# Weighting the probabilities in one turn per group instead of three in an attention and linear-layer kernel

## The chip, the cores and the metric

The kernel runs on one core of a Trainium2 chip. The metric is the device time of one execution in microseconds (us), the median of three runs. One further execution was recorded by the hardware profiler; its rows are what the prediction is worked out from.

## The reference

Eight sequences of 512 rows and 128 features go through causal attention with 16 heads, a residual and a layer norm, then through a linear layer whose input and weight are quantised to 6-bit floats in blocks of 32, a residual and a layer norm.

```python
q_lat = (x @ Wq_down).reshape(b, t, H, L)            # likewise k_lat, v_lat; H=16, L=64
q = concat([q_lat @ Wq_up_c, rope(q_lat @ Wq_up_e)])  # 8 features per head, likewise k
v = v_lat @ Wv_up
scores = einsum('bhqd,bhkd->bhqk', q, k) * scale      # causal mask
att = softmax(scores)
y = einsum('bhqk,bhkd->bhqd', att, v).reshape(b, t, c) @ Wc
x = layernorm(x + y)
out = layernorm(x + mxquant(x) @ mxquant(weight).T + bias)
```

## The kernel before, in words

The work is cut into 32 groups: 8 batches (sequences) of 4 groups of 4 heads. It is a software pipeline written out by hand. Each engine runs the same loop, `step(b, par)` over batches, inside it `g` over the four groups, and inside that 11 slots `s` (0 to 10). I call the 11 slots of one group a step, and steps 0 to 3 are those with g = 0 to 3. Each engine takes its instructions strictly in the order written; semaphores tie the engines together.

In the step of group n three groups are in work:

- Group n+2, `query_scores` (line 536) on TensorE: scores with queries on the partitions, of which only the row maximum is wanted. A group is six tiles of two PSUM banks, in two buffers (`sq_ps`). A half of a tile is made in every slot, an even slot's half last in its slot, an odd slot's half first. Tile 3 is made in slots 6 and 7, so its first half stands right behind the turn of slot 6. VectorE takes each tile's maximum (`query_max`, line 875); TensorE may write a tile only once VectorE has taken the tile two before it.
- Group n, `key_scores` (line 567) on TensorE: one bank of scores with keys on the partitions in each of the slots 0 to 9, in two buffers (`sk_ps`). ScalarE turns each bank into exponentials in `probs` (line 773). The key matmul of slot u waits until exponential u-2 is done (line 572). ScalarE has other copies in between: the layer norms' outputs (lines 726 and 737, four each, in slots 0 to 3 of steps 1 and 2), the copy of the transposed maxima `maxT` (line 718, slot 4 of each step), `xqT`, `yT`, `r_sb`.
- Group n-1, `weigh_values` (line 591) on TensorE: probabilities times values into `o_ps`. A turn takes, for its key blocks, one matmul per head; the four heads go to four strips of 32 output columns. These matmuls are float32, and each shows as two instructions. Before the change there are three turns: slot 0 (key block 0, 512 queries), slot 3 (block 1, 384 queries), slot 6 (blocks 3 and 2, 128 and 256 queries). The table `turns` (line 588) holds them and `cleared` (line 589) the wait on GpSimd. In all there are 16 matmuls and 1280 columns per head in a group.

GpSimd clears the part above the diagonal in `probs`: lines 1167 in slots 4 and 8 of the group's own step, lines 1176 and 1180 in slot 1 of the step after. Slot 6 needs all four, slots 0 and 3 only the first two. At each step's start GpSimd also splits the maxima in three bf16 parts (lines 1150 to 1158); TensorE transposes them in slot 3 (`mT`, line 508, right behind the turn of slot 3), ScalarE copies them, and SyncE writes them into `q_stack` by a DMA for the next step's keys.

One PSUM bank, `misc`, serves fourteen small uses per batch, in a fixed order (line 61): projections of the next sequences, transposes, the output projection (`attn`, slot 5 of step 1), the linear layer (`ffn`, slot 5 of step 0), each run by TensorE behind the turn of its slot.

The last turn of a group signals `o_ready`. ScalarE waits for it at slot 7 of steps 0 and 2, to copy `o_ps` out (line 767). VectorE's other work lies mostly in slots 6 and 7 of steps 0 and 1 (residual and statistics), in slots 4, 6, 8 and 9 of step 2 and in slots 2, 4 and 7 of step 3 (quantisation).

Of the kernel before, what the change touches and what calls it, by code (L numbers as in the profile page):

```python
# [126 lines left out]
def reached(eng, sem, count):  # L127

    if not isinstance(count, int) or count > 0:
        eng.wait_ge(sem, count)  # L130
# [14 lines left out]
def build(nc, x, xT_dram, downT, up, wc, ffn_w, ffn_b, rotary, out):  # L145
    with ExitStack() as ctx:
# [297 lines left out]
        def _(pe):  # L444

            pe.wait_ge(zeros_set, 2)
            for _ in range(WARM):
                pe.matmul(o_ps[:], ident_bf[:], ident_bf[:].unsqueeze(1).to_broadcast([P, T // P, P]),
                          start=True, stop=True)
# [3 lines left out]
            for i, loaded in enumerate((w_loaded["q"], w_loaded["k"])):  # L453
                pe.wait_ge(loaded, 16)
                up_i = up_sb[:, i * w:(i + 1) * w].rearrange("p (k d h) -> p k d h", k=3, h=2)
                for pair in range(H // 2):
                    mm = pe.matmul(cer[:, :, i, :, 2 * pair:2 * pair + 2],
                                   w_downT[:, i, pair * P:(pair + 1) * P], up_i,
                                   start=True, stop=True, skip_group_check=True)
            mm.then_inc(w_fused, 1)  # L460
            pe.wait_ge(w_fused_sb, 1)
            for i in range(2):
# [5 lines left out]
                if i == 0:  # L468
                    pe.wait_ge(w_loaded["v"], 16)
                    for pair in range(H // 2):  # L470
                        mm = pe.matmul(o_ps[:, 2 * DH * pair:2 * DH * (pair + 1)],
                                       w_downT[:, 2, pair * P:(pair + 1) * P], up_sb[:, 2 * w:],
                                       start=True, stop=True, skip_group_check=True)
# [3 lines left out]
            for t in range(TB):  # L477
                mm = pe.matmul(o_ps[:, t * C:(t + 1) * C], xT[0][:, t * P:(t + 1) * P], w_v[:],
                               start=True, stop=True)
# [105 lines left out]
                mm.then_inc(sk_ready, 1)  # L585


            turns = {0: [(0, 0, 512)], 3: [(1, 128, 512)], 6: [(3, 384, 512), (2, 256, 512)]}
            cleared = {0: 2, 3: 2, 6: 4}

            def weigh_values(n, g, s, b, par):


                if s == 0:
                    if g % 2 == 0:
                        reached(pe, o_taken, 2 * b + g // 2)
                    if g == 0:
                        pe.wait_ge(bank_taken["v"], b + 1)
                pe.wait_ge(diag_cleared, 4 * n + cleared[s])
                pr = probs[g % 2]  # L600
                for kb, q0, q1 in turns[s]:
                    for j in range(HG):
                        if kb == 2:
                            p_t = pr[:, HG, 2 * P * j:2 * P * (j + 1)]
                        else:
                            col = (0, T - P, None, T)[kb]
                            p_t = pr[:, j, col + q0:col + q1]
                        mm = pe.matmul(o_ps[VW * j:VW * (j + 1), q0:q1], v_aug[par][:, kb, HG * g + j, :],  # L608
                                       p_t, start=(s == 0 and g % 2 == 0), stop=(s == 6 and g % 2 == 1),
                                       skip_group_check=True)  # L610
                if s == 6:
                    mm.then_inc(o_ready, 1)

            def first_half(s):
# [2 lines left out]
            def step(b, par):  # L617
                for g in range(GROUPS):
                    n = GROUPS * b + g
                    for s in range(SLOTS):  # L620

                        q_args = (n + 2, g, s, b + (g >= 2), par if g < 2 else 1 - par)
                        if is_group(n + 2) and not first_half(s):
                            query_scores(*q_args)
                        if is_group(n) and s < KTILES:
                            key_scores(n, g, s, par)
                        if is_group(n - 1) and s in turns:
                            weigh_values(n - 1, (g - 1) % GROUPS, s, b if g else b - 1, par if g else 1 - par)
                        for i, (ug, us, what) in enumerate(misc_uses()):
                            if (ug, us) == (g, s) and use_happens(what, b, g):  # L630
                                use_misc(i, b, par)
                        if is_group(n + 2) and first_half(s):
                            query_scores(*q_args)
# [698 lines left out]
```

## Time and profile before

| | us |
|---|---|
| median of 3 runs | 420.32 (417.88 to 421.53) |
| the profiled execution | 421.97 |
| its span, first to last instruction | 420.4 |
| TensorE busy (share of the span) | 365.5 (87%) |
| VectorE busy | 318.1 (76%) |
| ScalarE busy | 250.1 (59%) |
| GpSimd busy | 232.2 (55%) |

The profile names the engines PE (TensorE), DVE (VectorE), ACT (ScalarE), POOL (GpSimd) and SP (SyncE). In rows of the timeline the columns are start, duration, engine, line, operation, output and input, the count of merged instructions, and in brackets the idle time before it with what ended it. A matmul's duration includes the time until its result is there, so successive matmuls overlap: what one costs TensorE is read from start to start.

### The profile page before, as it was taken

To read this page: it belongs to the slowest core of one execution; us is meant where nothing else is said; L and a number is where in the kernel's file an instruction comes from. 1 tells how busy PE (TensorE), PEld (TensorE's weight loads), DVE (VectorE), ACT (ScalarE), POOL (GpSimd) and SP (SyncE) were. 2 spreads that over 40 slices of the span, in tenths; PEclk is the share of its full clock that TensorE was granted. 3 is DMA by queue.
4 is the path that set the end of the run, shared out by engine and by line. 5 is a ranking of instruction groups with operands and counts; after the bars stand their busy time and mean duration, and the time that the engine had idled before them with its cause. 6 is when DMAs were issued, how large, how long until landed. Compare 5 with 4: busy or idle time off the path is not lost.

```text
span 420.4 us, 8130 instructions
## 1 busy us (share of the span) xinstructions
PE 365.5 (87%) x2859; PEld 188.8 (45%) x2859; DVE 318.1 (76%) x531; ACT 250.1 (59%) x497; POOL 232.2 (55%) x411
## 2 busy tenths in 40 slices
PE   7916997999989999899989998999899999987603
PEld 5413443445544554455445543554445445532302
DVE  3555774667798888978897889788988797856484
ACT  1220174776776678567857786677667666768300
POOL 9700133534377648664876477745785448446561
PEclk9755598999999999999999999999999999999965
DMA  8178347414741375236523654166405700001000
GB/s 242 44 176 187 99 95 182 106 52 94 182 105 53 78 177 131 60 88 151 123 61 88 159 113 101 53 161 142 103 27 141 164 28 26 4 4 51 2 25 25
DMA packets 31704, 40.99 MB, mean 98 GB/s; under 512 B 4128, under 2 KB 28064, under 8 KB 29504
## 3 DMA queue, kind: packets, MB, share of 16 engines
q1 hardware_dynamic: 30832, 39.69, 39.2%
q10 hardware_dynamic: 832, 0.79, 0.8%
q8 instruction: 23, 0.38, 0.4%
q14 instruction: 17, 0.14, 0.1%
HBM read 25.40 MB, written 14.68 MB: 95 GB/s over the span
## 4 chain that ended last, share of the span: by engine, by line
PE 53%; DVE 18%; POOL 10%; issue 6%; DMA 6%; ACT 5%; ACTq 1%; POOLq 0%; SPq 0%; DVEq 0%
PE o_ps L608 12%; PE sq_ps L558 11%; PE sk_ps L583 10%; DVE neg_max L875 9%; PE sq_ps L562 4%; PE misc L500 4%; DMA q_stack<-maxT 3%; POOL r_odd L1233 2%; POOL r_odd L1229 2%; ACT probs L773 2%; PE misc L532 2%; ACT x L737 2%; DVE t_q L968 1%; PE misc L523 1%; DMA k_rows<-e_parts 1%
## 5 line engine op out<-in xcount | busy, mean ns | idle before, releaser
L875 DVE TENSOR_REDUCE neg_max<-sq_ps 128x2 f32<-128x1024 f32 (+2 forms) x192 | 195.2, 1038 | 57.9 <-PE sq_ps L562 56.6
L773 ACT ACTIVATE probs<-sk_ps 128x512 f32<-128x512 f32 x320 | 183.3, 595 | 70.2 <-PE sk_ps L583 66.4
L558 PE MATMUL sq_ps<-k_stack,q_stack 72*128 72x512 bf16 (+3 forms) x512 | 119.4, 314 | 10.8 <-DVE neg_max L875 7.0
L583 PE MATMUL sk_ps<-q_stack,k_stack 128*128 128x512 bf16 (+3 forms) x512 | 116.5, 302 | 8.0 <-ACT probs L773 4.6
L1167 POOL TENSOR_SCALAR_AFFINE_SELECT probs<-probs 128x512 f32<-128x512 f32 x64 | 42.1, 658 | 94.8 <-ACT probs L773 94.8
L608 PE MATMUL o_ps<-probs,v_aug 128*32 128x512 f32 (+3 forms) x1024 | 89.7, 445 | 3.4 <-POOL probs L1180 3.0
L562 PE MATMUL sq_ps<-neg_mask,ident_bf 128*128 128x128 bf16 (+2 forms) x352 | 89.0, 253 | 0.0
L558 PEld LDWEIGHTS sq_ps<-k_stack,q_stack 72*128 72x128 bf16 x512 | 47.0, 100 | 75.8 <-issue 30.5
L583 PEld LDWEIGHTS sk_ps<-q_stack,k_stack 128*128 128x128 bf16 x512 | 42.5, 98 | 50.0 <-ACT probs L773 19.0
L1117 POOL TENSOR_SCALAR max_parts<-neg_max 128x16 bf16<-128x16 f32 x32 | 6.6, 207 | 59.5 <-DVE neg_max L875 59.5
L562 PEld LDWEIGHTS sq_ps<-neg_mask,ident_bf 128*128 128x128 bf16 x352 | 35.7, 101 | 5.6 <-issue 0.3
L608 PEld LDWEIGHTS o_ps<-probs,v_aug 128*32 128x32 f32 x1024 | 22.1, 108 | 29.3 <-issue 18.6
L1176 POOL TENSOR_SCALAR_AFFINE_SELECT probs<-probs 128x512 f32<-128x512 f32 x32 | 23.6, 738 | 0.0
L718 ACT ACTIVATE maxT<-misc 48x128 bf16<-48x128 bf16 x32 | 8.6, 268 | 22.2 <-PE misc L508 22.2
L1180 POOL TENSOR_SCALAR_AFFINE_SELECT probs<-probs 128x512 f32<-128x512 f32 x32 | 20.8, 651 | 0.0
L500 PE MATMUL misc<-xT,w_cer 128*128 128x512 f32 x36 | 19.5, 622 | 0.0
L726 ACT ACTIVATE out_sb<-r,shift,rstd 128x128 f32<-128x128 f32 x28 | 13.4, 487 | 9.5 <-POOL shift L1134 9.5
L737 ACT ACTIVATE x<-r,shift,rstd 128x128 f32<-128x128 f32 x28 | 13.6, 486 | 4.6 <-POOL shift L1134 4.6
L1124 POOL TENSOR_TENSOR rstd<-var_eps,neg_half 128x4 f32<-128x4 f32 x14 | 14.3, 1018 | 1.2
L798 DVE BATCH_NORM_STATS2 stats<-r 128x6 f32<-128x128 f32 x56 | 12.2, 280 | 0.5
L767 ACT ACTIVATE o_sb<-o_ps 128x512 f32<-128x512 f32 x16 | 9.6, 598 | 4.4 <-PE o_ps L608 3.7
L508 PEld LDWEIGHTS misc<-ident_bf,max_parts 128*48 128x48 bf16 x32 | 3.2, 99 | 19.8 <-issue 19.8
(153 smaller groups left out, 425.8 us busy)
## 6 DMA issues: line engine op xcount, KB each, us to landing
k_stack<-k_rows SPq DMA_DIRECT2D x15, 576.0 KB
q_stack<-q_rows SPq DMA_DIRECT2D x45, 192.0 KB
k_rows<-c_parts SPq DMA_DIRECT2D x24, 192.0 KB, 3.3
k_rows<-e_parts SPq DMA_DIRECT2D x21, 192.0 KB, 3.2
xT<-in_xT_dram SPq DMA_DIRECT2D x8, 256.0 KB, 2.9
x_res<-in_x_dram SPq DMA_DIRECT2D x8, 256.0 KB, 3.0
out_dram<-out_sb SPq DMA_DIRECT2D x7, 256.0 KB, 3.7
probs<-in_downT_dram SPq DMA_DIRECT2D x3, 512.0 KB, 5.3
```

Source lines behind the costliest of these rows:

```text
L500: mm = pe.matmul(misc[:], w_cer[:, kind, :], xT[par][:], start=True, stop=True)
L558: pe.matmul(bank[:, i * width:(i + 1) * width], q[0:STACK, h, qb * P:(qb + 1) * P], k[0:STACK, h, 0:width], start=(i == 0), stop=False, sk ...
L562: mm = pe.matmul(diag, ident_bf[:], neg_mask[:, 0:nh, :], start=False, stop=True, skip_group_check=True)
L583: mm = pe.matmul(ps_t[:, col:col + T - kb * P], k[:, h, kb * P:(kb + 1) * P], q[:, h, kb * P:T], start=True, stop=True, skip_group_check=True)
L608: mm = pe.matmul(o_ps[VW * j:VW * (j + 1), q0:q1], v_aug[par][:, kb, HG * g + j, :], p_t, start=(s == 0 and g % 2 == 0), stop=(s == 6 and ...
L737: ins = nc.scalar.activation(x1[:, t, :], r1[:, t, :], ACT.Identity, bias=shift[0][:, t:t + 1], scale=rstd[0][:, t:t + 1])
L773: nc.scalar.activation(probs[g % 2][:, s // 2, half:half + T], sk_ps[s % 2][:], ACT.Exp, scale=SCALE).then_inc(exp_ready, 1)
L875: nc.vector.tensor_reduce(dst, src, AX.X, ALU.max, negate=True).then_inc(sq_taken, 1)
L1124: nc.gpsimd.tensor_tensor(rstd[i][:], var_eps[i][:], neg_half[:], ALU.pow) \
L1167: nc.gpsimd.affine_select(out=d, in_=d, compare_op=ALU.is_ge, fill=0.0, base=0, pattern=[[0, 2], [0, 2], [1, P]], channel_multiplier=-1) \
L1176: nc.gpsimd.affine_select(out=d, in_=d, compare_op=ALU.is_ge, fill=0.0, base=0, pattern=[[0, HG], [1, P]], channel_multiplier=-1) \
L1180: nc.gpsimd.affine_select(out=d, in_=d, compare_op=ALU.is_ge, fill=0.0, base=0, pattern=[[0, HG], [1, P]], channel_multiplier=-1) \
```

## The change

All four key blocks of a group are weighed in slot 6. The turns of slots 0 and 3 are gone; the waits that stood at slot 0 (on `o_taken` and on the copy of the values) move to slot 6 with them. The matmuls, their sizes and their order by key block within the turn of slot 6 (0, 1, 3, 2) are otherwise the same.

```diff
-            turns = {0: [(0, 0, 512)], 3: [(1, 128, 512)], 6: [(3, 384, 512), (2, 256, 512)]}
-            cleared = {0: 2, 3: 2, 6: 4}
+            turns = {6: [(0, 0, 512), (1, 128, 512), (3, 384, 512), (2, 256, 512)]}
+            cleared = {6: 4}
...
-                if s == 0:
+                if s == min(turns):
...
-                                       p_t, start=(s == 0 and g % 2 == 0), stop=(s == 6 and g % 2 == 1),
+                                       p_t, start=(kb == 0 and g % 2 == 0), stop=(kb == 2 and g % 2 == 1),
...
-                if s == 6:
+                if s == max(turns):
                     mm.then_inc(o_ready, 1)
```

## Rows read from the trace of the kernel before

**Rows 1.** The page, busy time, share and instructions of each engine

```profile
PE 365.5 (87%) x2859; PEld 188.8 (45%) x2859; DVE 318.1 (76%) x531; ACT 250.1 (59%) x497; POOL 232.2 (55%) x411
```

**Rows 2.** The waits: who waited for whom, us in total, times, longest

```profile
ACT probs L773 <- PE sk_ps L583: 66.4, 87, 5.1
DVE neg_max L875 <- PE sq_ps L562: 56.6, 59, 4.3
```

**Rows 3.** Windows, steps 0 to 3 of a batch: length, busy us of the engines, clock, DMA

```profile
178.80:189.90 11.10, 11.10 (x95) 6.27 (x94) 8.52 (x18) 7.26 (x14) 7.33 (x14) 1.00 0.33 82
189.90:200.60 10.70, 10.70 (x91) 5.88 (x90) 8.63 (x20) 8.09 (x18) 4.53 (x12) 1.00 0.69 161
200.60:211.40 10.80, 10.42 (x87) 4.91 (x87) 9.37 (x13) 9.27 (x20) 9.22 (x15) 1.00 0.57 128
211.40:222.70 11.30, 9.92 (x85) 4.95 (x84) 11.17 (x15) 6.84 (x15) 7.66 (x12) 1.00 0.23 57
```

**Rows 4.** Windows, the whole batch after it

```profile
222.70:266.60 43.90, 42.13 (x351) 22.01 (x350) 37.69 (x62) 31.47 (x64) 28.75 (x50) 1.00 0.48 114
```

**Rows 5.** Timeline of PE, step 1

```profile
189.60 0.38 PE L583 MATMUL sk_ps<-q_stack,k_stack 128*128 128x512 bf16 x1
189.91 1.06 PE L608 MATMUL o_ps<-probs,v_aug 128*32 128x512 f32 x8
190.91 0.39 PE L558 MATMUL sq_ps<-k_stack,q_stack 72*128 72x512 bf16 x1
...
193.10 0.85 PE L608 MATMUL o_ps<-probs,v_aug 128*32 128x384 f32 x8
193.88 0.24 PE L508 MATMUL misc<-ident_bf,max_parts 128*48 128x128 bf16 x1
...
194.94 0.38 PE L583 MATMUL sk_ps<-q_stack,k_stack 128*128 128x384 bf16 x2
...
196.42 0.86 PE L608 MATMUL o_ps<-probs,v_aug 128*32 128x128 f32 x16
197.21 0.39 PE L558 MATMUL sq_ps<-k_stack,q_stack 72*128 72x512 bf16 x1
```

**Rows 6.** Timeline of ACT, step 1

```profile
194.10 0.60 ACT L773 ACTIVATE probs<-sk_ps 128x512 f32<-128x512 f32 x1
194.58 0.27 ACT L718 ACTIVATE maxT<-misc 48x128 bf16<-48x128 bf16 x1
194.74 1.22 ACT L773 ACTIVATE probs<-sk_ps 128x512 f32<-128x512 f32 x2
```

**Rows 7.** Timeline of PE and ACT, step 0

```profile
181.29 0.59 ACT L763 ACTIVATE xqT<-misc 128x512 f32<-128x512 f32 x1
...
182.96 0.39 PE L583 MATMUL sk_ps<-q_stack,k_stack 128*128 128x512 bf16 x1
183.19 0.38 PE L558 MATMUL sq_ps<-k_stack,q_stack 72*128 72x256 bf16 x2
```

**Rows 8.** Timeline of ACT, PE and DVE, step 2

```profile
205.90 1.74 ACT L773 ACTIVATE probs<-sk_ps 128x512 f32<-128x512 f32 x3
...
206.86 0.86 PE L608 MATMUL o_ps<-probs,v_aug 128*32 128x128 f32 x16
...
208.57 1.22 DVE L875 TENSOR_REDUCE neg_max<-sq_ps 128x2 f32<-128x1024 f32 x1
```

**Rows 9.** Timeline of PE and DVE, step 3

```profile
218.01 0.86 PE L608 MATMUL o_ps<-probs,v_aug 128*32 128x128 f32 x16 [0.50 <-POOL probs L1180]
...
219.79 0.38 PE L558 MATMUL sq_ps<-k_stack,q_stack 72*128 72x512 bf16 x1
...
220.69 2.68 DVE L875 TENSOR_REDUCE neg_max<-sq_ps 128x2 f32<-128x1024 f32 x3
```

**Rows 10.** Timeline of PE, the start of step 2 of the first batch

```profile
70.14 0.39 PE L583 MATMUL sk_ps<-q_stack,k_stack 128*128 128x512 bf16 x1 [2.36 <-DMA q_stack<-maxT]
70.46 1.91 PE L608 MATMUL o_ps<-probs,v_aug 128*32 128x512 f32 x8
```

## The prediction

> **What bounds the kernel now.** I read the page first. TensorE is busy for 87% of the span, VectorE for 76% [rows 1], so at first sight TensorE is the bound, and whatever spares TensorE time should help. But the waits say that the other engines wait for it in long pieces: ScalarE for key scores 66.4 us in 87 waits, VectorE for score tiles 56.6 us in 59 [rows 2]. So I went to windows that cut one batch in its four steps. In steps 0 and 1 TensorE has no idle time (11.10 of 11.10, 10.70 of 10.70 us). In step 2 it is 10.42 of 10.80, with ScalarE at 9.27 and VectorE at 9.37. In step 3 VectorE is the bound, 11.17 of 11.30 us, and TensorE has 9.92 [rows 3]. The next batch has the same sums and the same 43.90 us [rows 4], so one batch can be followed instruction by instruction, and this is the pattern for the others.
>
> What matters is where in a step the TensorE time lies. TensorE takes its work in order, and only two banks of key scores and two tiles of query scores can lie between it and the others. A turn on TensorE is a stretch in which neither ScalarE nor VectorE gets anything new.
>
> **What the change saves on TensorE.** The columns don't change. From start to start the turn of 512 columns costs 1.00 us (189.91 to 190.91), that of 384 costs 0.78 (193.10 to 193.88), that of 128 + 256 costs 0.79 (196.42 to 197.21) [rows 5]. The first two differ by 128 columns and 0.22 us, 0.0017 us per column, which leaves 0.12 to 0.14 us per turn beyond its columns. The third turn has two key blocks and costs what 384 columns in one block cost, so changing the block inside a turn is free. The key matmul ahead of a turn is followed after 0.31 us (189.60 to 189.91) [rows 5], ahead of a query matmul after 0.23 (182.96 to 183.19) [rows 7], so going in costs 0.08. One turn of 1280 columns is then 1280 x 0.0017 + 0.13 = 2.3 us. Three turns cost 2.57 + 3 x 0.08 = 2.81, one costs 2.38: TensorE is spared about 0.43 us per group, 14 us over 32 groups. Bounds: nothing, and all three differences at their largest, 0.5 us, 16 us.
>
> The Trainium skill says the same in kind: in "TensorEngine Tiling (Array Packing)", Key Properties, changing the tiling mode drains TensorE, while tiles of one mode run beside each other. The rows agree, with 0.08 us going in and 0.13 coming out. By this rule alone the change is a gain, the first rival below.
>
> **What the move costs.** In slots 0 and 3, 1.00 + 0.78 + 2 x 0.08 = 1.94 us of TensorE time are taken out. The turn of slot 6 becomes 2.3 - 0.8 = 1.5 us longer. What a step gains or loses is 1.5 us less the time by which TensorE now comes earlier to slot 6. Only if that were the full 1.94 us would the saving appear. I ask for each kind of step what is late next.
>
> Step 1. ScalarE has the four layer-norm outputs and the yT copy beside exponentials 0 to 5 here. From 194.10 exponential 3, the maxT copy and exponentials 4 and 5 run without a gap up to 195.96 [rows 6]. Key matmul 5 must wait for exponential 3 (end 194.70), and before the change it starts at 194.94, from where it takes 1.48 us to the turn at 196.42 (the projection `attn` and key matmul 6 lie between) [rows 5]. The chain on ScalarE before that starts with a layer-norm output that waits on GpSimd, and has only about 0.1 us of idle time, so exponential 3 ends at 194.6 at the earliest and TensorE reaches the turn at about 196.1, 0.3 us earlier than before. The first half of this step was paced by ScalarE all along, and the turns of slots 0 and 3 lay in its shadow. Loss 1.5 - 0.3 = 1.2 us. Behind the turn ScalarE has to wait, since it has caught up its two banks.
>
> Step 2. The same with the four outputs of the first layer norm. Exponentials 4, 5 and 6 run end to end from 205.90 [rows 8]. Key matmul 6 needs exponential 4, which ended at about 206.5; some 0.3 us of idle time before it can go. That gives the turn at about 206.5 to 206.6 instead of 206.86: loss 1.2 us. VectorE takes tile 3 at 208.57; its data had been there at 207.65 (start of the next query half behind the turn) + 0.8 = 208.4, so 0.1 to 0.2 us of the loss is hidden, and 1.1 reach VectorE. From there it is nearly without idle time until the next step's tile 3 [rows 3], so it hands the lateness on.
>
> Step 3. The turn already waits for GpSimd's last clearing, 0.50 us, at 218.01 [rows 9]. TensorE may come earlier, but the turn can't start earlier, as GpSimd is paced by VectorE's maxima of the step before. So the turn ends 1.5 us later, and with it tile 3: TensorE writes its first half at 219.79, VectorE starts on it at 220.69 where 220.5 was possible [rows 9]. VectorE, the bound of this step, gets it 1.3 us later. Loss 1.3 us.
>
> Step 0. The turn of slot 3 stood ahead of the mT transpose and key matmul 4, which started at 182.96 [rows 7]; without the turns that could be 181.0. But key matmul 4 needs exponential 2, which stands behind the xqT copy (181.29 before, at best 1.1 us earlier now), so it ends at about 181.6 to 181.7. TensorE stalls there for 0.6 us, and comes 1.94 - 0.6 = 1.3 us earlier to slot 6. Loss 0.2 us. VectorE has the residual and the statistics to do while the long turn runs, which covers its wait.
>
> The wait on the maxima's transpose in slot 3 now comes 1.9 us sooner and may have to wait for GpSimd's splitting; it is contained in the stalls above, and the DMA behind it has most of a step before its data is needed. The waits on `o_taken` and the values' copy move to a later slot, where what they wait for is long done: 0. SyncE's queue is ordered as before and its transfers are not held back by a turn: 0. ScalarE's `o_ps` copy in slot 7 of steps 0 and 2 comes right behind the turn as before.
>
> **Sum.** A full batch: 0.2 + 1.2 + 1.1 + 1.3 = 3.8 us on 43.9. The conditions in the code tell which steps have the load that makes the loss: step 0 seven times (7 x 0.2 = 1.4); step 1 six times (out_sb is written from the third batch on; 7.2); step 2 seven times (7.7); step 3 six times with query scores (7.8), and once without, for which I take 0.3. The four early steps without that load, the first batch's 1 to 3 and the second's step 1, gain their 0.43 us, and the first batch's also because a turn at the low clock leaves it (1.91 us at 70.46 after a wait of 2.36 us [rows 10]): I take -2 in all. The last turn (group 31) stands behind GpSimd's clearing and the linear layer, 0. Sum 1.4 + 7.2 + 7.7 + 8.1 - 2 = 22.4 us. The profiled execution took 421.97, 1.65 above the median of 420.32, so 444.4 by it and **442.7** against the median. Range of this case: half the losses for steps that adapt to the new order, to 1.4 times: 430 to 453.
>
> **Rivals.**
> (A) TensorE is the bound in the sense of its busy share, and the others catch up within the step. For it: steps 0 and 1 with no idle time on TensorE [rows 3], and the drain. Against it: ScalarE's gapless run at the same place [rows 6]. It gives -14 us: 406.
> (B) The stalls fill up with the saving: each of steps 0 to 2 breaks even because the tiles and banks made early cover the turn, and only step 3 loses. Then 7 x 1.3 - 23 x 0.43 = -1 us: 419. For it: ScalarE is busy for only 7.26 and 8.09 us of steps 0 and 1 [rows 3].
> (C) Nothing of the first half is gained: each of 31 steps pays 1.5 us less its 0.2 of slack on VectorE: +40 us, 460. It would also be so if TensorE's longer waits brought its clock down from the 1.00 that it holds in all four steps [rows 3]; the one place where it fell followed a wait of 2.36 us [rows 10], and the new waits are below 1 us.
>
> The forecast is on the slow side; A is the case of the other sign, decided by whether TensorE comes to slot 6 more than 1.5 us earlier in steps 1 and 2.
>
> **How the numbers follow.** Forecast 0.73, A 0.11, B 0.08, C 0.08. Faster by over 1% is A, 0.11; within 1% (about what a measurement here can tell) is B, 0.08; slower is the forecast and C, 0.81. The forecast's own range leaves out part of its 0.73, so I widen it towards C and a little down: 428 to 456.
>
> **What would show it.** In the changed profile: line 608 in one turn of 32 instructions, 2.3 us from its start to the next query matmul; its start per step moved up by about 1.3, 0.3, 0.3 and 0 us relative to the other engines' pace; a full batch of 47 to 48 us; ScalarE's waits on key scores well above 66 us and VectorE's on query scores well above 57, both right behind the turn; TensorE's waits on exponentials at key matmuls 3 to 6 of steps 1 and 2; VectorE idle over 1 us before tile 3 of step 3. Wrong it would be if a batch takes less than 43.9 us, or if ScalarE finishes exponential 3 of step 1 earlier than now.

## The result, and the profile after

The changed kernel takes 456.8 us (median of 4 runs, 452.14 to 458.89) against 420.88: ratio 1.083, interval 1.079 to 1.088. It is slower, as forecast, but by more than forecast: the median lies 14.1 us above the 442.7 of the forecast, 0.8 us above its range (428 to 456) and 3.2 us below the 460 of rival C. The profiled execution took 452.14 us, 30.2 more than that of before.

The page, and the waits that answer to [rows 1, 2]:

```profile
PE 373.8 (83%) x2859; PEld 200.9 (45%) x2859; DVE 319.7 (71%) x531; ACT 244.9 (54%) x497; POOL 230.6 (51%) x411
```

```profile
DVE neg_max L875 <- PE sq_ps L562: 77.5, 83, 3.3
ACT probs L773 <- PE sk_ps L583: 75.6, 96, 5.1
```

TensorE is busy for 8 us more although it has two changes of mode less in every group, and both VectorE (77.5 us) and ScalarE (75.6 us) wait longer for it. The first is a hint that its clock was lower somewhere. The same batch in windows, for [rows 3]; these are cut at the first key matmul of each step, those of [rows 3] about 0.3 us behind it, at the turn of slot 0:

```profile
183.80:195.00 11.20, 10.90 (x95) 6.49 (x94) 8.93 (x17) 7.44 (x15) 7.40 (x13) 1.00 0.38 96
195.00:206.90 11.90, 10.73 (x93) 6.06 (x91) 8.50 (x20) 7.62 (x17) 4.63 (x13) 1.00 0.69 164
206.90:218.40 11.50, 10.00 (x83) 5.04 (x83) 9.01 (x13) 9.24 (x20) 8.99 (x15) 1.00 0.48 102
218.40:231.40 13.00, 11.05 (x86) 5.94 (x85) 11.49 (x15) 6.40 (x14) 7.45 (x12) 0.87 0.18 50
```

The last row has a clock of 0.87: in step 3 TensorE ran at its lower level for a part. No full batch of the kernel before shows that.

From the timelines I took for each step its length (from the start of the key matmul of slot 0 to the next one) and the time from there to the start of the turn in slot 6:

| step | before: turn, length | after: turn, length | turn earlier by | longer by | forecast |
|---|---|---|---|---|---|
| 0 | 6.82, 11.09 | 5.46, 11.21 | 1.36 | 0.12 | 0.2 |
| 1 | 6.82, 10.73 | 6.41, 11.83 | 0.41 | 1.10 | 1.2 |
| 2 | 6.53, 10.74 | 6.31, 11.54 | 0.22 | 0.80 | 1.1 |
| 3 | 6.94, 11.34 | 7.25, 13.02 | -0.31 | 1.68 | 1.3 |
| batch | 43.90 | 47.60 | | 3.70 | 3.8 |

Step 1 on TensorE, for [rows 5]: the start of the step, the wait ahead of mT, the turn, what follows it, and the start of the next step.

```profile
195.04 0.38 PE L583 MATMUL sk_ps<-q_stack,k_stack 128*128 128x512 bf16 x1
...
198.69 0.22 PE L508 MATMUL misc<-ident_bf,max_parts 128*48 128x128 bf16 x1 [0.55 <-ACT yT L760]
...
201.45 2.36 PE L608 MATMUL o_ps<-probs,v_aug 128*32 128x512 f32 x32
203.74 0.39 PE L558 MATMUL sq_ps<-k_stack,q_stack 72*128 72x512 bf16 x1
...
206.87 0.38 PE L583 MATMUL sk_ps<-q_stack,k_stack 128*128 128x512 bf16 x1
```

The merged turn takes 2.29 us from start to start (201.45 to 203.74), where three took 2.57; the estimate was 2.3. But it starts only 0.41 us earlier in its step. ScalarE in the same place, for [rows 6]:

```profile
199.30 0.60 ACT L773 ACTIVATE probs<-sk_ps 128x512 f32<-128x512 f32 x1
199.77 0.27 ACT L718 ACTIVATE maxT<-misc 48x128 bf16<-48x128 bf16 x1
199.93 1.07 ACT L773 ACTIVATE probs<-sk_ps 128x512 f32<-128x512 f32 x2
```

Again exponential 3, the maxT copy and exponentials 4 and 5 run without a gap. ScalarE sets the pace of the first half, turns or none; experiment 4 tests this. Behind the turn it is ScalarE that waits, 2.57 us for the key scores of slot 7:

```profile
204.72 0.60 ACT L773 ACTIVATE probs<-sk_ps 128x512 f32<-128x512 f32 x1 [2.57 <-PE sk_ps L583]
```

Step 2 loses 0.80 us in its length, although its turn comes only 0.22 us earlier and is 1.50 us longer. The missing 0.5 us had been waits at the end of the step, before the query scores of slot 10 and, for the larger part (0.34 of 0.49 us from start to start), before the next key matmul. These are their rows in the kernel before:

```profile
209.84 0.40 PE L558 MATMUL sq_ps<-k_stack,q_stack 72*128 72x128 bf16 x4 [0.17 <-DVE neg_max L875]
...
211.07 0.38 PE L583 MATMUL sk_ps<-q_stack,k_stack 128*128 128x512 bf16 x1 [0.17 <-ACT probs L773]
```

VectorE does get tile 3 of step 2 1.13 us later in its step (9.37 us after the step's start instead of 8.24), and it takes part of that with it into step 3:

```profile
216.24 1.23 DVE L875 TENSOR_REDUCE neg_max<-sq_ps 128x2 f32<-128x1024 f32 x1 [1.27 <-PE sq_ps L562]
```

Step 3, for [rows 9], on TensorE, GpSimd and VectorE:

```profile
218.41 0.38 PE L583 MATMUL sk_ps<-q_stack,k_stack 128*128 128x512 bf16 x1
220.69 0.39 PE L558 MATMUL sq_ps<-k_stack,q_stack 72*128 72x512 bf16 x1 [1.90 <-DVE neg_max L875]
...
225.66 2.36 PE L608 MATMUL o_ps<-probs,v_aug 128*32 128x512 f32 x32
...
224.88 0.63 POOL L1180 TENSOR_SCALAR_AFFINE_SELECT probs<-probs 128x512 f32<-128x512 f32 x1
...
229.70 2.69 DVE L875 TENSOR_REDUCE neg_max<-sq_ps 128x2 f32<-128x1024 f32 x3 [1.36 <-PE sq_ps L562]
```

TensorE waits 1.90 us for VectorE's tile 4 of the group before (it was 0.68, since the turn of slot 0 had filled 1 us of it). Then the turn starts at 225.66, 0.15 us after GpSimd's last clearing ends (225.51), and VectorE, the bound of this step, stands still for 1.36 us ahead of tile 3. From tile 3 of step 2 to tile 3 of step 3 VectorE takes 13.46 us (216.24 to 229.70), before 12.12 (208.57 to 220.69, [rows 8, 9]): step 3 by itself costs 1.34 us, and the rest of its 1.68 came over from step 2. The clock in the same stretch, in windows of 2 us (the number before the last two is the granted clock):

```profile
218.00:220.00 2.00, 0.79 (x6) 0.40 (x4) 1.97 (x4) 1.14 (x3) 1.15 (x1) 1.00 0.92 212
220.00:222.00 2.00, 1.31 (x7) 0.72 (x8) 1.97 (x6) 0.08 (x1) 0.42 (x2) 0.81 0.02 5
222.00:224.00 2.00, 2.00 (x9) 0.90 (x8) 2.00 (x3) 1.38 (x3) 1.76 (x4) 0.50 0.00 0
224.00:226.00 2.00, 2.00 (x14) 1.12 (x16) 2.00 (x4) 1.49 (x5) 2.00 (x3) 0.84 0.00 1
226.00:228.00 2.00, 2.00 (x33) 0.90 (x25) 1.89 (x3) 0.57 (x2) 1.79 (x2) 1.00 0.02 5
```

It falls to 0.50 (the 1.2 GHz level) right behind the wait. This comes back in step 3 of every full batch.

Where the 30.2 us of the profiled execution lie, by the starts of the steps: the first batch's steps 1 to 3 and the start -1.2; the second batch +2.8; four full batches +16.4, of which 1.6 are one longer stretch of low clock; the seventh +5.2; the last batch's steps 0 and 1 +1.1; and the rest +5.9 (steps 2 and 3 without query scores, where ScalarE stands still behind the one turn for 2.39 and 2.02 us, and the last turn, 2.99 us, of which a part ran at the low clock).

### The profile page after: what moved, and what is told of

It reads as the page before. It is cut to its first block, busy times and chain, and to the rows that moved or that the text cites. A ratio compares the mean times of both kernels' runs of the same rounds, so it can differ in the third digit from the quotient of the medians.

```text
span 450.6 us, 8130 instructions
## 1 busy us (share of the span) xinstructions
PE 373.8 (83%) x2859; PEld 200.9 (45%) x2859; DVE 319.7 (71%) x531; ACT 244.9 (54%) x497; POOL 230.6 (51%) x411
## 4 chain that ended last, share of the span: by engine, by line
PE 53%; ACT 15%; POOL 9%; DVE 9%; issue 7%; DMA 5%; SPq 1%; ACTq 1%; POOLq 0%; DVEq 0%
PE o_ps L608 16%; PE sq_ps L558 11%; PE sk_ps L583 11%; ACT probs L773 10%; DVE neg_max L875 5%; PE sq_ps L562 4%; POOL rstd L1124 3%; DMA k_rows<-e_parts 2%; POOL probs L1167 2%; PE misc L532 2%; PE misc L503 2%; DMA q_stack<-maxT 2%; PE misc L523 1%; ACT x L737 1%; ACT out_sb L726 1%
## 5 line engine op out<-in xcount | busy, mean ns | idle before, releaser
L875 DVE TENSOR_REDUCE neg_max<-sq_ps 128x2 f32<-128x1024 f32 (+2 forms) x192 | 195.7, 1041 | 78.2 <-PE sq_ps L562 77.5
L773 ACT ACTIVATE probs<-sk_ps 128x512 f32<-128x512 f32 x320 | 182.5, 594 | 77.3 <-PE sk_ps L583 75.6
L558 PE MATMUL sq_ps<-k_stack,q_stack 72*128 72x512 bf16 (+3 forms) x512 | 123.7, 322 | 18.6 <-DVE neg_max L875 15.4
L583 PE MATMUL sk_ps<-q_stack,k_stack 128*128 128x512 bf16 (+3 forms) x512 | 123.6, 317 | 15.7 <-ACT probs L773 12.7
L1167 POOL TENSOR_SCALAR_AFFINE_SELECT probs<-probs 128x512 f32<-128x512 f32 x64 | 40.8, 637 | 124.3 <-ACT probs L773 124.3
L562 PE MATMUL sq_ps<-neg_mask,ident_bf 128*128 128x128 bf16 (+2 forms) x352 | 91.1, 259 | 0.0
L558 PEld LDWEIGHTS sq_ps<-k_stack,q_stack 72*128 72x128 bf16 x512 | 48.2, 103 | 69.4 <-issue 29.1
L608 PE MATMUL o_ps<-probs,v_aug 128*32 128x512 f32 (+3 forms) x1024 | 78.0, 446 | 1.2 <-POOL probs L1180 1.2
L608 PEld LDWEIGHTS o_ps<-probs,v_aug 128*32 128x32 f32 x1024 | 29.7, 111 | 43.8 <-issue 41.9
L562 PEld LDWEIGHTS sq_ps<-neg_mask,ident_bf 128*128 128x128 bf16 x352 | 36.7, 104 | 7.3 <-issue 1.9
L1176 POOL TENSOR_SCALAR_AFFINE_SELECT probs<-probs 128x512 f32<-128x512 f32 x32 | 23.5, 735 | 0.0
L1180 POOL TENSOR_SCALAR_AFFINE_SELECT probs<-probs 128x512 f32<-128x512 f32 x32 | 20.7, 647 | 0.0
L671 ACT ACTIVATE v_aug<-misc 128x256 f32<-128x256 f32 x14 | 4.6, 381 | 20.6 <-PE misc L503 20.6
```

The source lines that it names most:

```text
L558: pe.matmul(bank[:, i * width:(i + 1) * width], q[0:STACK, h, qb * P:(qb + 1) * P], k[0:STACK, h, 0:width], start=(i == 0), stop=False, sk ...
L562: mm = pe.matmul(diag, ident_bf[:], neg_mask[:, 0:nh, :], start=False, stop=True, skip_group_check=True)
L583: mm = pe.matmul(ps_t[:, col:col + T - kb * P], k[:, h, kb * P:(kb + 1) * P], q[:, h, kb * P:T], start=True, stop=True, skip_group_check=True)
L773: nc.scalar.activation(probs[g % 2][:, s // 2, half:half + T], sk_ps[s % 2][:], ACT.Exp, scale=SCALE).then_inc(exp_ready, 1)
L875: nc.vector.tensor_reduce(dst, src, AX.X, ALU.max, negate=True).then_inc(sq_taken, 1)
L1167: nc.gpsimd.affine_select(out=d, in_=d, compare_op=ALU.is_ge, fill=0.0, base=0, pattern=[[0, 2], [0, 2], [1, P]], channel_multiplier=-1) \
```

## The experiments

The times by step are read as in the table above, from one full batch.

**1 and 2. One turn moved alone.** Slot 3's turn into slot 6, and slot 0's into slot 3:

```diff
-            turns = {6: [(0, 0, 512), (1, 128, 512), (3, 384, 512), (2, 256, 512)]}
+            turns = {0: [(0, 0, 512)], 6: [(1, 128, 512), (3, 384, 512), (2, 256, 512)]}   # 1
+            turns = {3: [(0, 0, 512), (1, 128, 512)], 6: [(3, 384, 512), (2, 256, 512)]}   # 2
```

> Two turns: key block 0 in slot 0 as before, blocks 1, 3 and 2 in slot 6. Theory (pacing: a step loses what slot 6's turn grows by, less the time by which TensorE comes earlier to it, which ScalarE limits to 0.3 us in steps 1 and 2 and GpSimd to 0 in step 3): slot 6 grows by 0.65 us, so per step about -0.2 (step 0), +0.35, +0.35, +0.45: a batch of 44.9 us instead of 43.9, in all +6 us, ratio 1.015. Rival (the loss goes with the columns moved, wherever they come from): 384 of the 896 moved columns, 0.43 of the 3.7 us per batch: a batch of 45.5, +13 us, ratio 1.03. Rival (spared changes of mode are what counts): -7 us, ratio 0.985.

Measured: 433.12 us, ratio 1.028 (1.021 to 1.034). Steps 11.17, 11.21, 10.90, 12.09, a batch of 45.4, 1.5 longer where the theory said 1.0 and the rival by columns 1.6. Step 0 gained nothing, and steps 1 and 3 cost more (0.5 and 0.75). By the sum the rival by columns is the better one; experiments 8, 10 and 12 part them. In step 3 TensorE is held by GpSimd at the full clock:

```profile
216.10 0.39 PE L558 MATMUL sq_ps<-k_stack,q_stack 72*128 72x512 bf16 x1 [0.91 <-DVE neg_max L875]
...
220.98 1.50 PE L608 MATMUL o_ps<-probs,v_aug 128*32 128x384 f32 x24 [1.09 <-POOL probs L1180]
```

> Two turns: key blocks 0 and 1 in slot 3, blocks 3 and 2 in slot 6 as before. Theory (pacing): the wait on the first layer-norm output keeps TensorE from coming more than some 0.5 us earlier to slot 3, but what is late there is made up by slot 6, where TensorE has 0.3 us in hand; steps -0.2, +0.1, +0.1, +0.3 (the turn of slot 6 in step 3 now comes later than GpSimd's clearing): a batch of 44.2 us, in all +2 us, ratio 1.005. Rival (columns moved, 512 of 896): a batch of 46.0, +17 us, ratio 1.04. Rival (mode changes): -7 us, ratio 0.985.

Measured: 441.61 us, ratio 1.049 (1.043 to 1.055): my theory (1.005) misses, and by the sum the rival by columns is close again. In one batch the steps take 11.12, 11.38, 11.34 and 11.40 us, 45.24 in all, and in the next 11.13, 11.47, 11.24 and 13.03, 46.87; the mean of the two is what that rival said. Two things were wrong in the theory. In steps 1 and 2 nothing is made up by slot 6: in step 1 the turn of slot 3 comes only 0.21 us earlier (3.29 us into the step instead of 3.50) and is 0.86 us longer, and the turn of slot 6 comes 0.64 us later (7.46 instead of 6.82). Steps 1 and 2 lose 0.65 and 0.60 us in this batch. In step 3 the turn of slot 0 had lain in TensorE's wait for VectorE; moved, it leaves a wait of 1.57 us. At the full clock that costs the step 0.06 us only. But in every second batch the clock is low behind that wait, the turn of slot 3 takes 3.14 us instead of 1.71, and the step 1.7 us more:

```profile
219.00 0.39 PE L558 MATMUL sq_ps<-k_stack,q_stack 72*128 72x512 bf16 x1 [1.57 <-DVE neg_max L875]
...
221.16 3.14 PE L608 MATMUL o_ps<-probs,v_aug 128*32 128x512 f32 x16
```

```profile
218.00:220.00 2.00, 1.00 (x8) 0.58 (x9) 1.97 (x5) 0.09 (x2) 0.20 (x1) 1.00 0.31 90
220.00:222.00 2.00, 1.97 (x11) 0.57 (x13) 2.00 (x4) 1.66 (x3) 1.68 (x4) 0.67 0.00 0
222.00:224.00 2.00, 2.00 (x16) 0.40 (x8) 2.00 (x3) 0.00 (x0) 2.00 (x4) 0.50 0.00 0
224.00:226.00 2.00, 2.00 (x23) 1.18 (x23) 0.88 (x2) 1.17 (x3) 2.00 (x2) 0.98 0.00 0
```

**3 and 4. ScalarE relieved in steps 1 and 2**, in the kernel before and in the changed one. The four outputs of each layer norm are written in full only the first time; after that one column of the last one is written, and the rest is left out, so the results of experiments 3, 4 and 12 are wrong and only their times are used:

```diff
-                            ins = nc.scalar.activation(out_sb[:, t, :], r2[:, t, :], ACT.Identity,
-                                                       bias=shift[1][:, t:t + 1], scale=rstd[1][:, t:t + 1])
+                            cols = slice(0, C if b == 2 else 1)
+                            if b == 2 or t == TB - 1:
+                                ins = nc.scalar.activation(out_sb[:, t, cols], r2[:, t, cols], ACT.Identity,
+                                                           bias=shift[1][:, t:t + 1], scale=rstd[1][:, t:t + 1])
...
```

> The kernel before, with the four layer-norm outputs of ScalarE in steps 1 and 2 replaced, after their first batch, by one of one column (the rest of the output and of x1 is stale). Theory (pacing): in the three-turn kernel TensorE is the bound of steps 0 and 1 anyway, so little is gained: a batch of 43.3 to 43.9 us, ratio 0.985 to 1.0. Rival (VectorE short of query tiles, ScalarE without influence): the same; it is the partner of the next run that tells them apart.

Measured: 418.77 us, ratio 0.993 (0.988 to 0.998); steps 11.09, 10.74, 10.29, 11.44, a batch of 43.56.

> The changed kernel with the same cut on ScalarE. Theory (pacing): ScalarE no longer holds TensorE back ahead of the one turn in steps 1 and 2, whose losses of 1.1 and 1.3 us fall to 0.1 to 0.3 each; step 3 keeps its 1.3: a batch of 45.6 us instead of 47.6, in all 11 to 14 us below the changed kernel, ratio to the kernel before about 1.055. Rival (VectorE short of query tiles behind the long turn, whatever ScalarE does): a batch of 47.3 to 47.6 us, ratio 1.08.

Measured: 445.57 us, ratio 1.057 (1.050 to 1.064). The theory said 1.055, but that is luck, as the full batch it goes by missed. Steps 1 and 2 take 11.18 and 11.05 us instead of 11.83 and 11.54: ScalarE did hold TensorE there, and with it relieved the turn comes 1.06 us earlier in step 1 than in the kernel before, and the loss is 1.5 - 1.06 = 0.44. But step 3 takes 14.4 us instead of 13.0, and the batch 47.9 where 45.6 was said, more than even the rival's 47.6. What the whole execution gains over that of the changed kernel (6.1 us) lies in the first, the seventh and the last batch. In step 3 the low clock lasted 6.8 us instead of 3.4:

```profile
267.02 0.61 PE L558 MATMUL sq_ps<-k_stack,q_stack 72*128 72x512 bf16 x1 [1.90 <-DVE neg_max L879]
...
273.24 2.48 PE L608 MATMUL o_ps<-probs,v_aug 128*32 128x512 f32 x32
```

```profile
266.00:268.00 2.00, 0.98 (x4) 0.43 (x5) 1.97 (x5) 0.00 (x0) 0.20 (x1) 0.68 0.00 0
268.00:270.00 2.00, 2.00 (x10) 1.14 (x9) 2.00 (x4) 1.09 (x2) 1.65 (x4) 0.50 0.00 0
270.00:272.00 2.00, 2.00 (x9) 1.00 (x8) 2.00 (x3) 1.35 (x3) 2.00 (x4) 0.50 0.00 0
272.00:274.00 2.00, 2.00 (x14) 0.78 (x15) 1.89 (x3) 1.08 (x2) 2.00 (x2) 0.62 0.03 6
```

**5, 6 and 7. GpSimd's clearing earlier in step 3**, in the kernel before, in the changed one and in that of experiment 1:

```diff
-                            if (g, s) == (3, 0):
+                            if (g, s) == (3, 1):
                                 pool.wait_ge(magic_ready, 2 * b)
                                 nc.gpsimd.tensor_tensor(r_odd[:], t_q[:], c_odd[:], ALU.add)
```

> The kernel before, with GpSimd's r_odd sum moved in step 3 from slot 0 to slot 1 behind the two clearings, so that they end 1.3 us earlier. Theory (VectorE is the bound of step 3): TensorE's wait of 0.50 us at the turn goes, but VectorE could not have taken tile 3 earlier; a batch of 43.8 to 43.9 us, ratio 1.00. Rival (the wait on GpSimd is on the path): 0.5 us per batch, a batch of 43.4, ratio 0.99.

Measured: ratio 0.997 (0.993 to 1.001), steps 11.09, 10.73, 10.73, 11.35. The 0.50 us of [rows 9] were worth nothing; TensorE now waits 0.73 us for VectorE at the step's end instead.

> The changed kernel with the same move on GpSimd. In its profile the turn of step 3 starts 0.15 us after the last clearing ends, but TensorE's clock is at its lower level ahead of it, after a wait of 1.90 us, and TensorE is not idle there. Theory now (TensorE at the low clock comes to the turn when GpSimd is done anyway): nothing gained, the turn stays at 7.2 us into step 3, a batch of 47.5 to 47.6, ratio to the kernel before 1.08. Rival (the prediction's step: GpSimd's clearing holds the turn of step 3): the turn 1.0 to 1.3 us earlier, a batch of 46.4, ratio 1.06.

Measured: 453.67 us, ratio 1.069 (1.062 to 1.075). The turn of step 3 stays at 7.22 us, the step takes 13.2 (the turn is 0.2 us longer, its first part runs at the low clock), though the last clearing now ends 1.35 us ahead of the turn (227.57 + 1.08 on GpSimd, 230.00 on TensorE):

```profile
225.06 0.39 PE L558 MATMUL sq_ps<-k_stack,q_stack 72*128 72x512 bf16 x1 [1.90 <-DVE neg_max L875]
...
230.00 2.58 PE L608 MATMUL o_ps<-probs,v_aug 128*32 128x512 f32 x32
...
227.57 1.08 POOL L1180 TENSOR_SCALAR_AFFINE_SELECT probs<-probs 128x512 f32<-128x512 f32 x1
```

> Block 0 in slot 0, blocks 1, 3 and 2 in slot 6, with the same move on GpSimd. Without the move (first experiment) the turn of step 3 waited 1.09 us for GpSimd at the full clock and the step took 12.09 us. Theory: here the wait on GpSimd is real, it goes nearly whole; step 3 takes 11.3 to 11.5 us (VectorE's own work is then the bound), a batch of 44.6 to 44.8 instead of 45.4, ratio 1.015 instead of 1.028. Rival (GpSimd without influence, VectorE late for another reason): a batch of 45.4, ratio 1.028.

Measured: 429.21 us, ratio 1.011 (1.005 to 1.018); step 3 takes 11.58 us instead of 12.09 and the turn comes at 6.0 instead of 7.17 us. Where the clock is full, GpSimd's wait is real. Of its 1.09 us 0.51 reach the step's end; behind it TensorE waits 0.69 us for VectorE.

**8. Blocks 0 and 1 in slot 0.**

```diff
+            turns = {0: [(0, 0, 512), (1, 128, 512)], 6: [(3, 384, 512), (2, 256, 512)]}
```

> Two turns: key blocks 0 and 1 in slot 0, blocks 3 and 2 in slot 6 as before. Theory (a step's change is what the turn grows by, less what was idle or is won ahead of the next wait): in step 3 the growth of 0.65 us falls into TensorE's wait for VectorE (0.68 us) and costs nothing; in steps 0 to 2 TensorE is spared one turn's 0.2 us, but in steps 1 and 2 ScalarE gets its second bank 0.65 us later, of which it has about 0.4 us in hand; steps -0.2, +0.1, +0.1, -0.1, a batch of 43.8 us, ratio 0.995 to 1.003. Rival (any merging costs, by the columns moved, 384 of 896): a batch of 45.5, ratio 1.03. Rival (changes of mode are what counts): 43.0, ratio 0.98.

Measured: 431.18 us, ratio 1.015 (1.008 to 1.023), above the 1.003 that I gave at most. Steps 11.19, 11.21 (11.56 in the batch before), 11.38 and 11.32, a batch of 45.1 to 45.5. Step 3 pays nothing for a turn of 1.71 us in slot 0, as said: it fills the wait, which is gone from the profile. The same 384 columns moved into slot 6 cost that step 0.75 us in experiment 1, so the rival by columns, which the batch's sum again suits better than my theory, falls as an account of where the time goes. In steps 1 and 2 I was wrong by 0.4 to 0.7 us: the turn of slot 6 comes at 7.30 and 7.18 instead of 6.82 and 6.53, nearly the whole growth later. ScalarE has nothing in hand at the start of these steps: it now waits 0.79 us for its second bank in step 1 (0.14 before) and 0.44 us in step 2 (0 before), so what delays the first banks delays all behind them.

**9. One turn more.** Block 3 alone in slot 5:

```diff
+            turns = {0: [(0, 0, 512)], 3: [(1, 128, 512)], 5: [(3, 384, 512)], 6: [(2, 256, 512)]}
```

> Four turns instead of three: block 3 goes alone into slot 5, block 2 stays in slot 6, blocks 0 and 1 as before. It measures what one more turn costs beyond its columns. Theory (0.08 us going in and 0.13 coming out, from the rows of before): steps 0 and 1, where TensorE has no idle time, 0.2 us longer each, step 2 0.1 to 0.2, step 3 0.2 to 0.4 (slot 5 now waits for GpSimd too): a batch of 44.6 us, ratio 1.015. Rival (a change of mode is free): steps 0 to 2 unchanged, a batch of 44.1, ratio 1.005.

Measured: 428.42 us, ratio 1.017 (1.011 to 1.024). Steps 11.58, 11.01, 10.74, 11.68, a batch of 45.0. In step 1, where TensorE is never idle, one more turn costs 0.28 us; in step 2 nothing; in step 3 0.34, with a wait of 0.72 us for GpSimd at the turn of slot 5. Step 0 pays 0.49: the new turn stands ahead of the linear layer there, which comes 0.44 us later in its step, and VectorE's residual waits 0.44 us for it, where it had not waited at all. A turn of its own thus has a price of 0.2 to 0.3 us: the saving that the change aimed at exists.

**10, 11 and 12. The wait of step 3 filled.** The changed kernel with eight matmuls without use in slot 0 of step 3; in 10 with GpSimd's sum moved, in 12 with that and ScalarE relieved:

```diff
+                        if is_group(n - 1) and (g, s) == (3, 0):
+                            reached(pe, o_taken, 2 * b + 1)
+                            for _ in range(8):
+                                pe.matmul(o_ps[:], ident_bf[:], ident_bf[:].unsqueeze(1).to_broadcast([P, T // P, P]),
+                                          start=True, stop=True)
```

> The changed kernel with GpSimd's sum moved (as in the sixth experiment) and eight bf16 matmuls of 512 columns without use in slot 0 of step 3, in the 1.90 us in which TensorE waits there for VectorE; they write o_ps, which is free then and is cleared by the turn. Theory (the wait brings TensorE's clock down, and the low clock keeps TensorE from coming earlier to the turn): the clock stays at 1.00, the turn of step 3 comes at 6.0 us instead of 7.2, the step takes 11.7 to 11.9 us instead of 13.2, a batch of 46.4, ratio 1.04 to 1.05. Rival (the low clock has nothing to do with the wait, or costs nothing): the step stays above 13 us, ratio 1.07.

> The same filling without the move on GpSimd. Theory: the clock stays up, but then GpSimd's last clearing, at 7.1 us into step 3, holds the turn: the step stays at 12.9, a batch of 47.5 us; only the half-clock stretches elsewhere in the run can make it shorter in all, ratio 1.07 to 1.08. Rival (the low clock alone costs): step 3 at 11.8, ratio 1.045.

> All three reliefs on the changed kernel: ScalarE's layer-norm outputs cut to one column after their first batch (the output and x1 are stale there), GpSimd's sum moved, the filling in step 3. Theory (each step then loses only 1.5 us less its own lead of TensorE: 1.36, 1.06, 0.71 and 0.9 us): steps of 11.2, 11.2, 11.05 and 11.8 us, a batch of 45.2 instead of the 43.56 of the kernel before with the same cut on ScalarE; ratio to the kernel before about 1.03. Rival (TensorE's merged turn itself costs more than its parts): a batch above 46.5.

| | steps 0, 1, 2, 3 | batch | ratio |
|---|---|---|---|
| changed kernel | 11.21, 11.83, 11.54, 13.02 | 47.60 | 1.083 |
| 6: sum moved | 11.21, 11.83, 11.55, 13.22 | 47.8 | 1.069 |
| 11: filled | 11.21, 11.83, 11.55, 13.02 | 47.61 | 1.089 (1.080 to 1.099) |
| 10: both | 11.21, 11.84, 11.55, 11.81 | 46.41 | 1.067 (1.057 to 1.076) |
| 12: both, ScalarE relieved | 11.21, 11.18, 11.05, 11.80 | 45.24 | 1.041 (1.034 to 1.048) |

Each relief of step 3 alone gives nothing, both together 1.2 us. Experiments 10 and 12 move the same 896 columns as the change and lose 2.5 us (46.41 against 43.90) and 1.7 us (45.24 against the 43.56 of experiment 3) per batch instead of 3.7: what the move costs goes by what stands beside it, not by columns. With the filling alone, the clock of step 3 stays full and GpSimd holds the turn at the same place (row of 11); with both, the turn comes at 6.03 us (rows of 10: the step's start, the filling, the end of the wait, the turn).

```profile
228.98 2.36 PE L608 MATMUL o_ps<-probs,v_aug 128*32 128x512 f32 x32 [1.18 <-POOL probs L1185]
```

```profile
222.28 0.38 PE L583 MATMUL sk_ps<-q_stack,k_stack 128*128 128x512 bf16 x1
222.50 1.89 PE L630 MATMUL o_ps<-ident_bf 128*128 128x512 bf16 x8
224.57 0.39 PE L558 MATMUL sq_ps<-k_stack,q_stack 72*128 72x512 bf16 x1 [0.18 <-DVE neg_max L880]
...
228.31 2.36 PE L608 MATMUL o_ps<-probs,v_aug 128*32 128x512 f32 x32
```

The times in all follow less well than the steps: 10 should be 1.045 and is 1.067, which is what its rival said, and its steady batch is 1.4 us shorter than that of 6 while the ratios of the two are the same within their intervals. Low clock elsewhere makes up for a part: in its profiled execution (456.5 us, longer than its median of 449.87) step 2 of the first batch, steps 1 and 2 of the seventh and the last batch had it (step 1 of the seventh took 13.35 us, in the changed kernel 11.73). What these ratios have beyond the steps is not settled further.

## Why the prediction was right, and where it missed

- **The saving.** 2.29 us for the merged turn against 2.3 said; a turn's own price, said 0.21 us, was 0.28 in step 1 of experiment 9. The saving is there and is outweighed in the full batches. Where the other engines have less to do, some steps do get shorter: step 3 of the first batch takes 9.65 us instead of 9.90, step 0 of the seventh 10.68 instead of 10.89. The Trainium skill says in "TensorEngine Tiling (Array Packing)", Key Properties, that changing the tiling mode drains TensorE. The rows agree, and coming out of a turn the change of number type alone is not the reason: behind the eight float32 matmuls of line 503, which use the full array, the bf16 matmul starts 0.11 us after the last of them (219.68 to 219.79 in the kernel before), as they do after each other. Going in, the two are not told apart.
- **A step loses 1.5 us less the time by which TensorE comes earlier to slot 6.** Shown for steps 0 and 1: 1.5 - 1.36 = 0.14 (0.12 measured), 1.5 - 0.41 = 1.09 (1.10), and with ScalarE relieved 1.5 - 1.06 = 0.44 (0.44 in experiment 4). That ScalarE is what holds TensorE in steps 1 and 2 is shown by the same experiment.
- **Step 2** lost 0.80 us in its length instead of 1.1, since the end of that step had held waits already, most of them for ScalarE. On VectorE the 1.1 is there (1.13), and the rest appears in step 3, as the forecast's passing on of lateness.
- **Step 3, the step that failed.** The prediction took the new waits to be below 1 us and the clock to stay at 1.00. It had left out that the turn of slot 0 filled TensorE's wait for VectorE. Without it the wait is 1.90 us, the clock drops behind it, and TensorE arrives so late that GpSimd's clearing, which the prediction named as the holder, is only just as late. Experiments 6, 11 and 10 show both holders: taking away either changes nothing. The size came out right, 1.3 said and 1.34 measured on VectorE (1.68 in the step's length, with what step 2 passed on), and that is luck as far as the clock goes: at the full clock GpSimd alone gives the same step (experiment 11), so the low clock that was left out cost these batches nothing. In the batch ahead of the seventh it lasted longer, and cost 1.6 us.
- **The sum.** The full batches came out at 3.70 against 3.8, where 0.3 less in step 2 and 0.4 more in step 3 cancel. The sum was 22.4 against 30.2 us because of the ends: steps 2 and 3 of the last batch and the last turn, +1.4 said, +5.9 measured, and longer stretches of low clock, 1.6 us in one batch and part of the 5.2 of the seventh. The second batch's step 1, which was to gain 0.43, lost 0.29.
- **The median** is another 4.7 us above the profiled execution. The four runs order by their granted clock: 452.14 us at 0.901, 456.17 and 457.42 at 0.895, 458.89 at 0.884. That the low clock makes this spread is likely by that, and not tested.
- **The rivals.** Faster by the drain (406) fell. All cancelling but in step 3 (419) fell by steps 1 and 2. Rival C (460) is nearer to the median than the forecast is, but its first reason fell, as step 0 loses 0.12 us and not 1.3; its second, that longer waits bring the clock down, came true in step 3. No experiment that does the whole work gave a kernel faster than the one before; the nearest is experiment 5, which can't be told from it. Experiment 3 (0.993) leaves work out.

## What to carry to other kernels

A block of work on the engine with the largest busy share can be free where that engine would wait (experiment 8 in step 3, and the eight matmuls of experiment 11, 1.89 us, which left the step at 13.02), and what it costs is decided by what stands beside it. Before several pieces are gathered into one to save a fixed price (here 0.2 to 0.3 us each), mark for each piece whether it lies in another engine's pace: in steps 1 to 3 two of the three turns did for the most part, and gathering them cost 3.7 us per batch to save 1.7. And where two holders end close to each other (here within 0.2 us), an experiment that takes away only one can show no gain although both matter together.

## What had not been expected of the hardware

TensorE's clock fell to 0.50 in a kernel that keeps it busy for 83% of the span, behind waits of 1.57 us (every second batch of experiment 2; in the others the same wait did not bring it down) and 1.90 us (step 3 of every full batch of the changed kernel), and it stayed there although the matmuls that followed were dense, for 3.4 us in most batches of the changed kernel and for 6.8 in experiment 4. The prediction had taken the place of [rows 10] for the only one where the clock fell in the kernel before; it was also low for most of the time up to 53.5 us and from 401.6 us to the end. Eight matmuls without use in that wait kept it at 1.00 in the step. The Trainium skill, "TensorE: Matmul & The Clock Gate", "HAM oscillation — how this bites in real kernels", tells of gaps between matmul bursts that bring the clock down; the rows here agree in kind, at shorter gaps than those of its example. What decides whether a given wait brings it down stays open.
